# One group of hat weights made by GpSimd from the distances, without ScalarE's relu, and the order of the next groups on ScalarE and TensorE

### Which function is being tuned?

```python
off = _conv2d(x, offset_w, offset_b, S, PAD).reshape(N, P, 2, HO, WO)
py = off[:, :, 0] + ky[None, :, None, None] + hh[None, None, :, None]
px = off[:, :, 1] + kx[None, :, None, None] + ww[None, None, None, :]
...
val = corner(y0, x0) * (1 - wy1) * (1 - wx1) + corner(y0, x0 + 1) * (1 - wy1) * wx1 \
    + corner(y0 + 1, x0) * wy1 * (1 - wx1) + corner(y0 + 1, x0 + 1) * wy1 * wx1
...
y = jnp.einsum('ncphw,ocp->nohw', sampled, deform_w.reshape(COUT, CIN, P))
y = (y - running_mean) * (gamma * inv) + beta      # per channel
return y * jax.nn.sigmoid(y)
```

### What was edited?

In group 2, taps 3 and 4, ScalarE's relu goes. GpSimd reads the distances as soon as they are there, writes the f16 highs as min(d, 2048) - 2048 straight from them, then clamps the upper 64 partitions of AB in place in the same way, and then subtracts the highs to get the lows, tap by tap as before. The hats of this group so become negative in x and in y, and their product stays as it was. The waits of groups 3 and 4 on the relu's semaphore count one less. On TensorE the positions of group 4 stand ahead of the hats of tap 4 instead of behind them. On ScalarE the relu of group 3 stands ahead of the copy of tap 3's x hats instead of behind it.

```diff
             for c in range(2, CHUNKS):
                 t = taps_of(c)
                 pool.wait_ge(lo_ready, t.start)
-                pool.wait_ge(hat_ready, c - 1)
-                high_halves(c)
+                if c == 2:
+                    pool.wait_ge(abs_ready, c + 1)
+                    pool.tensor_scalar(HS[:, t.start:t.stop, :], AB[:, c, :].rearrange("p (t n) -> p t n", n=L), HATS, HATS,
+                                       ALU.min, ALU.subtract).then_inc(hi_ready, TAPS_IN_BANK)
+                    pool.wait_ge(hi_ready, t.stop)
+                    pool.tensor_scalar(AB[HALF:P, c, :], AB[HALF:P, c, :], HATS, HATS, ALU.min, ALU.subtract)\
+                        .then_inc(minus_hat, 1)
+                    pool.wait_ge(minus_hat, c + 1)
+                else:
+                    pool.wait_ge(hat_ready, c - 2)
+                    high_halves(c)
                 for tap in t:
                     low_half(c, tap)
...
             y_hats(3)
+            positions(4)
             hats(4)
-            positions(4)
             gather(1)
...
             keep_x(0)
             distances(2)
-            whole_hats(2)
             keep_x(1)
             keep_products(0)
             keep_x(2)
             distances(3)
+            whole_hats(3)
             keep_x(3)
-            whole_hats(3)
             keep_x(4)
             distances(4)
             whole_hats(4)
```

### Where does the old version spend its time?

How to read it: one execution, slowest core, us unless ns; L and a number is a source line. 1 busy time by engine, 2 the same in 40 slices (tenths; PEclk the granted TensorE clock), 3 DMA queues, 4 the chain that set the end, 5 groups by cost and what they waited for, 6 DMA issues and landing times.

```text
span 75.2 us, 1314 instructions; the slowest of 8 cores (74.6 to 75.2 us)
## 1 busy us (share of the span) xinstructions
PE 66.9 (89%) x436; PEld 43.6 (58%) x436; DVE 56.5 (75%) x108; ACT 49.3 (66%) x102; POOL 24.8 (33%) x49
## 2 busy tenths in 40 slices
PE   5999698889999999996999979979999998997940
PEld 2355476445463587764785738758875774755510
DVE  4407797897898195989999999999996288268720
ACT  1562899989832718999899994969940468229500
POOL 7930026488998403080000023134312005003200
PEclk9999999999999999999999999999999999999998
DMA  1879999950000000044440000000000000000001
GB/s 11 230 156 288 305 255 179 215 80 0 0 0 0 4 9 0 0 94 108 105 105 10 0 0 0 0 4 0 9 0 0 0 0 0 0 0 0 0 0 35
DMA packets 2902, 4.14 MB, mean 55 GB/s; under 512 B 880, under 2 KB 2448, under 8 KB 2768
## 3 DMA queue, kind: packets, MB, share of 16 engines
q1 hardware_dynamic: 2704, 4.00, 23.2%
q10 hardware_dynamic: 192, 0.06, 0.3%
HBM read 3.21 MB, written 0.07 MB: 44 GB/s over the span
## 4 chain that ended last, share of the span: by engine, by line
PE 58%; DVE 12%; issue 12%; ACT 10%; POOL 3%; POOLq 1%; DVEq 0%
PE PSUM L636 7%; PE PSUM L512 6%; PE PSUM L433 5%; DVE HST L1149 5%; PE PSUM L485 4%; PE PSUM L838 3%; PE PSUM L476 3%; PE PSUM L792 3%; PE PSUM L614 3%; PE PSUM L820 3%; PE PSUM L596 2%; DVE MN L1192 2%; PE PSUM L446 2%; PE PSUM L830 2%; DVE HC L1160 2%
## 5 line engine op out<-in xcount | busy, mean ns | idle before, releaser
L1149 DVE TENSOR_TENSOR_SCAN HST<-DA,DBX 128x512 f32<-128x512 f32 x10 | 12.4, 1236 | 0.5 <-ACT DA L949 0.3
L1083 DVE TENSOR_TENSOR MB<-PSUM,WX 128x1024 f32<-128x1024 f32 (+1 forms) x10 | 10.8, 1115 | 1.6 <-ACT WX L871 1.1
L636 PE MATMUL PSUM<-HC,WIDE 128*128 128x256 f32 x40 | 10.2, 382 | 0.0
L614 PE MATMUL PSUM<-BC,SELBC 128*128 128x256 bf16 x40 | 6.8, 273 | 1.4 <-DVE DBX L1135 0.5
L636 PEld LDWEIGHTS PSUM<-HC,WIDE 128*128 128x128 f32 x40 | 6.9, 190 | 1.0 <-DVE HC L1165 0.2
L333 POOL TENSOR_TENSOR HS<-AB,HS 64x256 f16<-64x256 f32 x7 | 4.6, 673 | 6.6 <-DVE HS L1073 6.3
L1135 DVE TENSOR_TENSOR DBX<-PSUM,U 128x512 f32<-128x512 f32 x10 | 6.7, 667 | 0.0
L433 PE MATMUL PSUM<-WARM 128*128 128x512 bf16 x14 | 5.7, 524 | 0.9 <-POOL WARM L309 0.9
L1160 DVE TENSOR_TENSOR HC<-HST,PSUM 128x512 f32<-128x512 f32 x9 | 6.1, 676 | 0.0
L871 ACT ACTIVATE WX<-PSUM 128x512 f32<-128x512 f32 x9 | 5.3, 592 | 1.1 <-PE PSUM L476 0.7
L614 PEld LDWEIGHTS PSUM<-BC,SELBC 128*128 128x128 f16 x40 | 3.3, 97 | 4.5 <-DVE HC L1160 1.2
(11 more groups left out here) (197 smaller groups left out, 147.9 us busy)
## 6 DMA issues: line engine op xcount, KB each, us to landing
WIDE<-in_wide SPq DMA_DIRECT2D x1, 1216.0 KB, 9.9
SMALLW<-in_small SPq DMA_DIRECT2D x1, 416.0 KB, 11.5
DTG<-DT SPq DMA_DIRECT2D x6, 64.0 KB, 2.0
U<-UP SPq DMA_DIRECT2D x6, 64.0 KB, 2.0
SELBC<-in_selbc SPq DMA_DIRECT2D x1, 256.0 KB, 11.5
FIRST<-in_first SPq DMA_DIRECT2D x1, 252.0 KB, 3.3
SELXY<-in_selxy SPq DMA_DIRECT2D x1, 192.0 KB, 3.6
SELPH<-in_selph SPq DMA_DIRECT2D x1, 192.0 KB, 3.9
```

The source lines that it names most:

```text
L614: mm = pe.matmul(bank(to)[:, j * L:(j + 1) * L], SELBC[:, SJ * t + SU * u + j, :], scan_order(BC[:, g, :], g), start=True, stop=True)
L636: mm = pe.matmul(to, WIDE[:, W_SUMC if g < NG else W_SUMH, :], scan_order(HC[:, n % 2, j, :], g), start=(n == 0 and j == 0), stop=last)
L1083: dve.tensor_tensor(MB[:, t % M_RING, chs[0]:chs[1], :], bank(HAT_BANKS[t % 2] + 1, 2).rearrange("p (c n) -> p c n", c=NC2)[:, chs[0]:chs[ ...
L1149: dve.tensor_tensor_scan(HST[:, i, :, :].rearrange("p s n -> p (s n)"), DA[:, n % DA_RING, :, :].rearrange("p s n -> p (s n)"), DBX[:, i, ...
```

### How long did it take before?

| | |
|---|---|
| time, median of 3 runs | 77.05 us (77.03 to 77.09) |
| the profiled execution's own time | 77.01 us |
| its span, slowest core | 75.2 us |
| spans of the 8 cores | 74.6 to 75.2 us |
| TensorE matmul busy | 66.9 us (89%) |
| VectorE busy | 56.5 us (75%) |
| ScalarE busy | 49.3 us (66%) |
| GpSimd busy | 24.8 us (33%) |

### What did the forecast say?

TensorE was taken to set the pace from tap 3's x hats to YG; tap 5 about 0.15 us earlier carries through YG to the end, 77.05 - 0.15 = 76.90 us, range 76.62 to 77.20.

### Did it help?

The edit cost 6.3% of the run time.

The kernel after takes 81.92 us (81.87 to 82.12, 4 runs), the kernel before 77.07 us on the same chip (77.03 to 77.17): a ratio of 1.0631, 95% interval 1.0615 to 1.0647. It is slower by 4.85 us, 6.3%. The profiled execution took 81.94 us.

A forecast was written before the change was run, and what follows sets the result against it.

The forecast's parts named there:

- the sizing of GpSimd's work: GpSimd, group 2: added pass over 64x512 sized as the highs' 0.62 us plus 0.09 us hand-over, together 0.71.
- The other side: Clamp takes 0.3 us longer than highs, or ScalarE's delay reaches last gather: 77.25 us; slower by over 0.2% given 0.22.
- The late start of tap 3: Tap 3's lows on GpSimd come about 0.2 us later, at 13.64, pushing TensorE's chain by 0.2.
- the 11.53 forecast: GpSimd can start group 2's highs at about 11.53 instead of 12.05, 0.52 us earlier.
- the forecast's own sum: Tap 5's x hats on TensorE: 16.42 + 0.2 + 0.2 - 0.04, given as 16.6 to 16.65 instead of 16.78.
- the 0.2 us of hand-over between matmuls: TensorE before tap 5: the 0.35 us gap at 16.42 closes except for about 0.2 us between matmuls.
- the gain of 0.15 us: Tap 5's earlier x hats win about 0.15 us, bringing YG at 23.09 and all behind it earlier by that.
- The delay on ScalarE: Copies at 15.24 and 17.24 and table load at 18.46 pushed by 0.2 + 0.2 us, with just enough room on TensorE.

### Why was the prediction wrong?

**The main cause.** Two GpSimd passes that apply min and subtract to 512 elements take 1.93 and 1.92 us, against 0.62 for a pass of two multiplies on the same tile. They delay the lows of tap 3, on which TensorE waits, by about 2.6 us more than intended; TensorE then stands idle for 3.44 us instead of 0.56, and its granted clock drops to 0.50 (1.2 GHz), on seven of eight cores in the profiled execution, which costs about as much again. With both passes turned into multiplies and all else kept, the kernel took 76.94 us instead of 81.92.

The loss can be laid out in steps, each a kernel that ran, against the kernel before as it ran beside them:

| kernel | us | step |
|---|---|---|
| before | 77.05 | |
| only the two moves of order | 76.66 | -0.39 |
| the full change, with multiplies in GpSimd's passes | 76.94 | +0.28 |
| the full change, min and subtract, TensorE kept busy in the hole | 79.50 | +2.56 |
| the full change | 81.92 | +2.42 |

The third step is what the slow operations do: twice 1.93 - 0.62 = 2.62 us, with 2.56 in the time. The fourth is the clock.

**The step that failed** was the sizing of GpSimd's work: the highs at the 0.62 us of the row they replace, and the clamp at the same 0.62 plus 0.09 for the hand-over. The row was of a pass of mult and mult; the change writes min and subtract. I matched tile, types and engine and took the operation as free, though no row of GpSimd in that profile had a min or a subtract with a constant. The passes measured 1.93 and 1.92 us, the hand-over 0.08.

**The other side was named but far too small.** I had the clamp 0.3 us slower than the highs and an end of 77.25 us, itself just outside the range of 76.62 to 77.20 that I gave. Both passes were 1.3 us slower, and I gave no thought to the clock, which was 1.00 throughout the stage before. Between 13 and 16 us on the slowest core no matmul ran; from 16 to 22 us the clock was 0.50 under steady work. The Trainium skill, "TensorE: Matmul & The Clock Gate", Part 1, says that the clock is gated by how busy the array has been of late, with 1.2 GHz for the idle state and 2.4 GHz for the busy one; the trace agrees on the two levels, with 0.50 and 1.00 in the stretches that lie wholly on one side.

**What held.** The late start of tap 3 even with cheap passes was forecast at 0.2 us. With multiplies and an add in the passes, on a core in step with the one before (tap 1's x hats at 10.79 us in both), tap 3 started at 13.75 instead of 13.48, 0.27 later. GpSimd's highs started at 11.62 and not at the 11.53 forecast, as the hand-over behind the lows of tap 2 was 0.17 us, which accounts for the difference. The forecast of 76.90 us is within 0.1 us of the 76.94 and 76.84 us that the two kernels with multiplying passes took; it was a forecast for a kernel with other operations in it.

**A right number from a wrong sum.** Tap 5 was forecast at 16.6 to 16.65 us and started at 16.63 in the kernel with multiplies and an add, against 16.78 before. But the forecast's own sum, 16.42 + 0.2 + 0.2 - 0.04, is 16.78, so no gain at all; the 16.6 to 16.65 does not follow from it. The term that it had too much was the 0.2 us of hand-over between matmuls that was to remain of the gap: with the moves alone tap 5 started at 16.36, right behind the gather, and the 0.27 of the later tap 3 on top gives the 16.63. That number, and with it the gain of 0.15 us, was in part luck.

**What the argument passed over.** The gain came from the moves, not from taking the relu off ScalarE. Group 3's relu ahead of a copy and the positions ahead of tap 4's hats took off 0.39 us alone, as tap 5 started at 16.36 instead of 16.78. The GpSimd part gave 0.28 of that back even with passes of 0.62 us: it starts earlier than the relu let it, but the second pass it adds is longer than what it saves, and tap 3 starts 0.27 later. I had entered this cost in the sum, but not that without it the change would gain more. The delay on ScalarE, forecast at 0.4 us for the copies of tap 4 and tap 5 and the table load behind them, came in part: with multiplies and an add in the passes they started 0.49, 0.33 and 0.19 us later than before, with the moves alone the copies 0.22 and 0.06 us later and the table load 0.08 earlier. In neither did it reach YG, which started at 22.97 and 22.70 us against 23.09.

**What stays open.** Why core 3 kept its clock at 1.000 through the same hole is not shown; on the others it fell between 14 and 18 us, in the hole or shortly behind it, so a core's moment may matter, but that was not tested. Nor is it known how the clamp could be done on GpSimd at the short price: an add of -2048 is short, but no short form of the min was found.

### What carries over to other kernels?

A duration read from the profile holds for the operation in it, not only for the engine, tile and types: before work is moved to GpSimd, look for a row with the same arithmetic, and where there is none, treat the price as unknown. If a subtract of a constant can be written as an add of its negative beside a multiply, the pass took a third of the time here. When a change can open a hole of some microseconds in front of TensorE, price the slow matmuls behind it as well: here the 2.6 us of delay cost another 2.4 through the clock, and ten matmuls on zeros in the hole got that part back (79.50 us instead of 81.92).

### What did the runs show of the hardware that was not expected?

- GpSimd, `tensor_scalar` over 512 elements a partition, f32 in: mult and mult 0.62 us, mult and add 0.62, min and mult 1.93, mult and subtract 1.93, min and subtract 1.93, min alone 1.50, subtract alone 1.49. It was the same for 128 partitions with f16 out and for 64 in place in f32, where both were run. The Trainium skill, "GPSIMD Engine Reference", section 4.1, has one-input elementwise work (its row is on add, mul and max) on this engine at roughly line rate. The trace agrees only roughly for the multiplying passes (0.62 us, against 0.43 us for VectorE's min and subtract over 128x512 in f32 in the same stage of the kernel before); with min or subtract a pass took 4.5 times those 0.43 us, and there the measurement decides.
- TensorE's granted clock fell to half with an idle time of 3.44 us on seven of eight cores, and in another run with 2.59 us on all eight. On some cores it fell within the idle time, on others up to about 1.6 us after the matmuls had begun again. It stayed near half for about 3 to 6 us of work behind the hole, and nothing fell when the idle time was broken by 2.13 us of matmuls on zeros.
